# Graph attention over 16 batches: three PSUM banks for S and two for S^T instead of two and three

### Which function is being tuned?

```python
q, k, v = heads(x @ Wq), heads(x @ Wk), heads(x @ Wv)        # 8 heads of 32
scores = einsum('bhnd,bhmd->bhnm', q, k) / sqrt(32)
scores = where(adj.astype(bool)[:, None], scores, -inf)
attn = softmax(scores, axis=-1)
out = einsum('bhnm,bhmd->bhnd', attn, v)                      # heads are joined again
x = layernorm(x + relu(out) @ Wo)                             # over the 256 features
```

### Which lines change?

S has three banks, so the product of tile n waits for the maximum of tile n-3 and not n-2. S^T has two banks, so a seed, or the first matmul of a tile without a seed, waits for the exponential two tiles before it and not three. The number of tiles that seeds run ahead (AHEAD = 2) stays. The eight banks are still all in use.

```diff
 AHEAD = 2
-ST_BANKS = 3
+S_BANKS, ST_BANKS = 3, 2
...
-        ps_s = [psum(f"ps_s{i}") for i in range(2)]
+        ps_s = [psum(f"ps_s{i}") for i in range(S_BANKS)]
         ps_st = [psum(f"ps_st{i}") for i in range(ST_BANKS)]
...
+        def s_bank(b, n):
+
+            return ps_s[b.count(TILES, n) % S_BANKS]
...
-                wait(pe, max_done, b.count(TILES, n - 1))
-                pe.matmul(ps_s[n % 2][:, :], q_pack[b.parity][0:ROWS, g * HG + i, t * P:(t + 1) * P],
+                wait(pe, max_done, b.count(TILES, n + 1 - S_BANKS))
+                pe.matmul(s_bank(b, n)[:, :], q_pack[b.parity][0:ROWS, g * HG + i, t * P:(t + 1) * P],
...
-                dve.tensor_tensor_reduce(ps_s[n % 2][:, :], ps_s[n % 2][:, :], mask[b.parity][:, t, :], 1.0, -3.0e38,
+                dve.tensor_tensor_reduce(s_bank(b, n)[:, :], s_bank(b, n)[:, :], mask[b.parity][:, t, :], 1.0, -3.0e38,
```

### Where does the old version spend its time?

The page is one execution under the profiler, slowest core; times in us unless marked ns, Lnnn a source line. Parts: engine busy times, 40 slices in busy tenths (PEclk is TensorE's granted clock), DMA queues, the critical chain, the costliest instruction groups (busy, mean ns, idle before and its releaser), DMA issues.

```text
span 736.2 us, 12529 instructions
## 1 busy us (share of the span) xinstructions
PE 694.9 (94%) x3672; PEld 408.7 (56%) x3672; DVE 568.6 (77%) x1477; ACT 597.9 (81%) x1156; POOL 534.7 (73%) x430
## 2 busy tenths in 40 slices
PE   7789999999999999999999999999999999999983
PEld 6454556555655555566555555665565556555422
DVE  3687788888888888788888978788897888887412
ACT  3159888989898898989888898979889898989871
POOL 4008887868788787878888787878878787988821
PEclk9789999999999999999999999999999999999896
DMA  7767664546648565675757566665846567480101
GB/s 224 168 165 138 140 161 116 172 109 173 158 105 205 121 185 109 168 145 129 181 123 198 110 169 127 157 153 122 215 106 179 105 187 150 96 169 4 58 30 57
DMA packets 98947, 102.80 MB, mean 140 GB/s; under 512 B 40000, under 2 KB 66112, under 8 KB 98880
## 3 DMA queue, kind: packets, MB, share of 16 engines
q1 hardware_dynamic: 97792, 100.95, 57.8%
q10 hardware_dynamic: 1088, 1.05, 0.4%
HBM read 34.60 MB, written 8.39 MB: 58 GB/s over the span
## 4 chain that ended last, share of the span: by engine, by line
PE 80%; DVE 7%; ACT 5%; issue 4%; DMA 2%; POOL 1%; SPq 0%; ACTq 0%; POOLq 0%; DVEq 0%
PE ps_st L423 17%; PE ps_pv L439 16%; PE ps_s L406 15%; PE ps_short L473 9%; PE ps_short L503 7%; PE ps_short L486 6%; DVE ps_s L642 5%; PE ps_short L452 4%; PE ps_st L427 3%; ACT probs_t L554 2%; PE ps_short L462 2%; ACT ps_st L564 2%; DVE lo_q L656 1%; PE ps_short L493 1%; DMA k_pack<-lo_k 1%
## 5 line engine op out<-in xcount | busy, mean ns | idle before, releaser
L642 DVE CUSTOM_DVE_ANT_0 ps_s<-ps_s,mask 128x512 f32<-128x512 f32 x512 | 352.1, 699 | 105.3 <-PE ps_s L406 101.2
L554 ACT ACTIVATE probs_t<-ps_st 128x512 f32<-128x512 f32 x512 | 304.4, 600 | 76.8 <-PE ps_st L423 61.6
L751 POOL TENSOR_TENSOR probs_sum<-probs_sum,probs_t 128x512 f32<-128x512 f32 x248 | 315.6, 1302 | 12.7 <-ACT probs_t L554 8.2
L406 PE MATMUL ps_s<-k_pack,q_pack 96*128 96x512 f32 x512 | 230.9, 452 | 11.7 <-DVE row_max L642 10.6
L564 ACT CAST ps_st<-mask_t 128x512 f32<-128x512 bf16 x384 | 229.3, 597 | 3.1 <-DMA mask_t<-mask 0.7
L423 PE MATMUL ps_st<-q_pack,k_pack 97*128 97x512 f32 x512 | 225.4, 443 | 5.2 <-ACT ps_st L564 5.2
L751 POOL TENSOR_TENSOR probs_sum<-probs_t 128x512 f32<-128x512 f32 x124 | 155.0, 1279 | 94.4 <-ACT probs_t L554 94.4
L423 PEld LDWEIGHTS ps_st<-q_pack,k_pack 97*128 97x128 f32 x512 | 97.5, 191 | 107.3 <-ACT ps_st L564 48.0
L439 PE MATMUL ps_pv<-probs_t,v_sb 128*32 128x512 f32 x1024 | 129.7, 601 | 0.7 <-ACT attn_t L593 0.7
L406 PEld LDWEIGHTS ps_s<-k_pack,q_pack 96*128 96x128 f32 x512 | 100.2, 196 | 34.8 <-DVE row_max L642 21.6
L642 DVE DVE_READ_ACCUMULATOR2_ANT row_max<- 128x1 f32 x512 | 72.1, 141 | 0.0
(11 more groups left out here) (97 smaller groups left out, 722.2 us busy)
## 6 DMA issues: line engine op xcount, KB each, us to landing
adj_in<-in_adj SPq DMA_DIRECT2D x32, 512.0 KB, 4.1
q_pack<-hi_q SPq DMA_DIRECT2D x64, 256.0 KB, 4.2
k_pack<-hi_k SPq DMA_DIRECT2D x64, 256.0 KB, 5.5
q_pack<-lo_q SPq DMA_DIRECT2D x32, 256.0 KB, 3.7
k_pack<-lo_k SPq DMA_DIRECT2D x32, 256.0 KB, 5.9
y<-in_x SPq DMA_DIRECT2D x16, 512.0 KB, 3.7
out<-y SPq DMA_DIRECT2D x16, 512.0 KB, 3.4
x_in<-in_x SPq DMA_DIRECT2D x30, 256.0 KB, 3.3
```

What stands on the lines that cost most here:

```text
L406: pe.matmul(ps_s[n % 2][:, :], q_pack[b.parity][0:ROWS, g * HG + i, t * P:(t + 1) * P], k_pack[b.parity][0:ROWS, g * HG + i, :], start=Tru ...
L554: act.activation(probs_t[:, slot_of(g, t), i, :], ps_st[n % ST_BANKS][:, :], ACT.Exp, scale=SCALE).then_inc(probs_ready, 1)
L642: dve.tensor_tensor_reduce(ps_s[n % 2][:, :], ps_s[n % 2][:, :], mask[b.parity][:, t, :], 1.0, -3.0e38, ALU.add, ALU.max, row_max[b.parity ...
L751: ins = pool.tensor_tensor(probs_sum[g][:, i, :], so_far[:, i, :], probs_t[:, slot_of(g, t), i, :], ALU.add)
```

### How long did it take before?

| what | value |
|---|---|
| time, median of 3 | 734.59 us |
| profiled execution: time, span | 738.1 us, 736.2 us |
| granted TensorE clock, mean of the span | 0.972 |
| TensorE matmuls busy | 694.9 us (94%) |
| VectorE busy | 568.6 us (77%) |
| ScalarE busy | 597.9 us (81%) |
| GpSimd busy | 534.7 us (73%) |
| chain that ended last, by engine | PE 80%, DVE 7%, ACT 5%, issue 4% |

### What happened to the run time?

Change in run time: +1.6%.

The changed kernel takes 746.33 us (median of four runs, 744.3 to 746.9), against 734.54 us for the kernel before beside it. The ratio is 1.0157, 95% interval 1.0135 to 1.0179: slower by 11.8 us.

A forecast was written before the change was run, and what follows sets the result against it. TensorE set the pace before; ScalarE was to become as tight. From 734.6 us, less about 5 for the third S bank, plus 21 for unabsorbed seed delay, it forecast about 751 us, range 734 to 773.

The forecast's parts named there:

- The cause and the side: On ScalarE, every seed now waits for the exponential issued just before it; slower at 751 us, chance of slower 0.77.
- ScalarE's slack: ScalarE's waiting for S^T in the kernel before, 61.6 us, claimed hardly more than the added seed delay.
- Where TensorE waits: On TensorE, seeds come later, so it waits for them instead of for maxima; no separate size given.
- The size of the wait: On ScalarE, each of some 352 seeds starts 0.14 to 0.21 us later, 49 to 74 us in all.
- The 0.21: Upper delay per seed on ScalarE, with the trace at the seam of batches cited for already waiting seeds.
- The share that arrives: About a third of the 62 us of ScalarE delay is no longer absorbed by its slack: 21 us added.
- ScalarE as tight as TensorE: With the seed delays nearly using up its slack, ScalarE binds as tightly as TensorE; no separate size given.
- The third S bank: S on TensorE gains a tile of lead over maxima: 16 us at most, say 5 surviving once ScalarE binds.
- The step that the extra lead covers nearly all waits for maxima: One more tile of lead for S covers nearly all of the 21.6 us its weight loads waited for maxima.
- The lost tile of lead of the unseeded tiles: On TensorE, S^T tiles without a seed also lose a tile of lead; no size given.
- The strongest way to the other side: ScalarE's waits for S^T absorb the later seeds and nearly all 16 us return: 724 us; chance of faster 0.16.

### Why was the prediction right in direction and mechanism, and where its sizes missed?

The main cause of the 11.8 us is ScalarE's wait for its own last instruction. With two S^T banks, a seed overwrites the bank that the exponential issued just ahead of it is reading. So it can no longer start 0.49 us after that exponential, while it is still running; it starts 0.63 us after, when it has ended. With this one wait put into the kernel before, and all banks as they were, the kernel took 748.56 us against 735.54, which is 13.2 us by the ratio of 1.0180. Ten batches in the middle of the run, at a granted clock of 1.00, took 424.26 us before, 430.40 after the change, and 430.66 with this wait alone.

Point by point:

- **The cause and the side.** The prediction said that every seed would wait for ScalarE's own exponential, that the trace of before already shows this at the seam of two batches, and that ScalarE's slack would not absorb it all. All three held. It gave 751 us, slower; measured were 746.33 us.
- **Where TensorE waits held in part.** TensorE was to wait for seeds instead of for maxima. The weight loads of S^T that start within 0.1 us of the end of their seed grew from 73 to 120, of 384 seeded tiles, and the waits for maxima fell. But waits of S^T for an exponential, which were in no term of the sum, came up as well: 24.2 us of them, against 0.3 before.
- **The size of the wait missed.** The prediction put 0.14 to 0.21 us on each of some 352 seeds, 49 to 74 us, and counted with 62. Measured on seeds behind a single exponential it is 0.14 us (median spacing 0.49 before, 0.63 after), the lower end. On the whole engine, with the wait alone, ScalarE's busy time and its idle time before seeds grew by 38.0 us together, less than 352 times 0.14, in part because the single instructions became shorter (600 to 595 and 597 to 590 ns on average). The 0.21 came from the first seed of a batch, which is no measure for the others: the code has two more waits ahead of it, and it starts 0.10 us after the exponentials have ended in the changed kernel too, not 0.03.
- **The share that arrives came out near the guess.** "About a third" was to remain after the slack; no row gave it, so that it fits is luck. The slack was also read too wide: 61.6 us is the whole span, and between 90 and 690 us it is 51.8. With the seeds' wait alone, 24.1 of the 38.0 us were taken from ScalarE's idle time before the exponentials, and 13.2 us, a third, reached the time. The prediction's 21 us for this term was a third of too large a whole.
- **"ScalarE as tight as TensorE" was too strong.** After the change ScalarE is busy 626.0 of 742.4 us and still waits 45.5 us for S^T. It doesn't run out of time. But its share of the chain that ended last went from 5% to 18%: more of its work lies on the path that decides the time.
- **The third S bank gave little, as predicted.** At most 16 us were seen in it, 5 credited. With two S^T banks the third S bank is worth 3.4 us (750.38 us without it, 746.33 with it, ratios 1.0204 and 1.0157). The step that the extra lead covers nearly all waits for maxima missed: 8.5 of the 21.6 us remain. And much of what it removes comes back: next to the kernel with two and two banks, waits for maxima fall by 9.8 us, and waits of S^T for the exponential rise by 11.7. In the ten batches in the middle it gives 0.2 us (430.59 without it, 430.40 with it). The rest of the 3.4 us lies outside these batches, where the granted clock differs as well (after 690 us it is 0.80 without the bank and 0.89 with it), so how much of it is the bank's own stays open.
- **The lost tile of lead of the unseeded tiles** was named but not priced. With this wait alone the kernel took 737.36 us against 735.54: 3.2 us by the ratio, which three of the ten runs pull up (742 us at a granted clock of 0.97), and 1.8 by the medians. In the ten batches in the middle it costs 0.5 us.

The parts add up: 13.2 + 3.2 - 3.4 = 13.0 us, against 11.5 by the ratio of 1.0157. The 1.5 us between them are within the intervals of the ratios. That the forecast's rise of 16 us came near the 11.8 is in part luck: its share of a third was guessed, and the unpriced wait of the unseeded tiles fills some of the gap that the too large term leaves.

The strongest way to the other side, 724 us, needed ScalarE's waits for S^T to absorb the later seeds whole. They absorbed about two thirds.

Two statements of the Trainium skill bear on the mechanism. Its page "ScalarE: Activation LUTs", section "What ACT_TABLE_LOAD costs", says that activations issued back to back overlap by about 93 ns; the trace of before roughly agrees: two exponentials of about 0.60 us take 1.10 us together, an overlap of 0.10, and a seed, which is a copy, starts 0.49 us after the start of an exponential, an overlap of 0.11. Its page "PSUM — Partial Sum Buffer", section "Engine vs sequencer instructions", says that an increment attached to an instruction fires when that instruction completes; the trace after agrees, as the waiting seed starts 0.03 us after the end of the exponential (416.26 + 0.60 to 416.89).

### What carries over to other kernels?

When a buffer is taken away, look whether some wait now points to the instruction just ahead on the same engine. Before, the wait pointed one exponential further back and cost nothing; pointed at the last instruction it ends the overlap of two instructions, here 0.14 us in each of some 352 places. The seeds here run two tiles ahead: with three banks their wait was free, with two it was not. Seeds that run only one tile ahead, with two banks, would not point at the last instruction either; no run shows what they would cost. And price a bank moved elsewhere by both neighbours: the idle time that it removes in one place can turn up at the next wait.

### What was not expected of the hardware?

TensorE's named waits for seeds did not grow although the seeds came later. With the seeds' wait alone, the weight loads of S^T waited 39.0 us for seeds against 48.0 before, while their idle time put down to "issue" rose from 47.8 us in 58 places to 60.6 in 73. The total before these loads grew by only 8.8 us (107.3 to 116.1).

The names mislead here. Of the 48.0 us before, only 15.3 us, in 41 of 79 places, end within 0.1 us of the end of the tile's own seed. In most of the other places the seed had ended over 1 us earlier, so it was not the seed that held the load back. With the seeds' wait alone, 19.7 of the 39.0 us end with the seed. And of the 384 seeded tiles, the load starts within 0.1 us of the end of its seed in 73 before, in 119 with the seeds' wait alone and in 120 after the change. So more loads do follow straight on a late seed. How the slowdown is shared among TensorE's own gaps stays open.
